# Writing a division in place of its second operand: two attentions, a quantized feed-forward and eight experts on one core

### What does this kernel compute?

```
x = LN(x + linear_attention(x))       # 16 heads, exp features, m = 64
x = LN(x + fp4_feed_forward(x))       # blockwise quantized weights and activations
x = LN(x + softmax_attention(x))      # 16 heads of 16, low-rank keys and values, rotary by head
x = LN(x + experts(x))                # 8 experts, top 2, capacity 160 per group of 4096 tokens
```

```
attn = softmax(q @ k.T / 4);  out = attn @ v;  x + out @ wo.T
```

### Which lines change?

The change has four parts. `oe` writes its product into `den` and not into `Ob`, and `og` sends it from there. So `c1` waits for the multiplication on POOL (`pool_at`) and no longer for the landing of `og`, and `od`, which overwrites `den`, waits for that landing in its place. `FETCH` goes from 13 to 14, which puts the loads of the next group behind `og` on SP. At the start of the experts the chain of the last chunk and its `eb` load come before the weights of experts 4 to 6, and the four tiles of `fo` come six units later. At the end, the first half's scatters come before the second half's mixing.

```
-FETCH = 13
+FETCH = 14
...
-        yield [("yp", g, 1), ("ys", g, 0), ("yn", g, 1), ("ys", g, 1)]
+        yield [("ys", g, 0), ("yp", g, 1), ("yn", g, 1), ("ys", g, 1)]
...
-    plan.extend(("we", e) for e in range(4, 7))
-
     def second():
-        for stages in (("oa",), ("ob", "oc"), ("od",), (), ("oe",), ("og",)):
+        for stages in (("oa",), ("ob", "oc"), ("od",), (), (), ("oe",), ("og",)):
             yield [(stage, 15, 3) for stage in stages]
-        yield [("fl", 60)]
+        yield [("fl", 60), ("we", 4)]
+        for e in (5, 6):
+            yield []
+            yield [("we", e)]
+        yield []
         for T in range(60, 64):
             yield [("fo", T)]
         yield [("we", 7), ("st2", 60), ("ap2", 60)]
...
         def c1(n, qc):
             w.wait_ge(pe_V, at["V", n, 16 * qc + 15])
             x = at["c1", n, qc]
-            w.wait_ge(ld_at, 64 * (x - 1))
+            w.wait_ge(pool_at, x - 1)
             copy(Ob, bank(3)).then_inc(act_Ob, 1)
...
         def oe(n, qc):
-            eng.tensor_tensor(Ob, Ob, den, ALU.mult).then_inc(pool_at, 1)
+            eng.tensor_tensor(den, Ob, den, ALU.mult).then_inc(pool_at, 1)
...
         def od(n, qc):
-            w.wait_ge(pool_at, x - 1)
+            w.wait_ge(ld_at, 64 * (x - 1))
             load(den, rd.unsqueeze(1).to_broadcast([4, 32, 512])).then_inc(ld_den, 16)
...
         def og(n, qc):
-                load(aTb[b % 2][r + 16 * i:r + 16 * i + 16, g // 2, 512 * qc:512 * qc + 512], Ob[32 * i:32 * i + 16, :]).then_inc(ld_at, 16)
+                load(aTb[b % 2][r + 16 * i:r + 16 * i + 16, g // 2, 512 * qc:512 * qc + 512], den[32 * i:32 * i + 16, :]).then_inc(ld_at, 16)
```

### What does the profiler show before the change?

The page is one execution under the profiler, slowest core; times in us unless marked ns, Lnnn a source line. Parts: engine busy times, 40 slices in busy tenths (PEclk is TensorE's granted clock), DMA queues, the critical chain, the costliest instruction groups (busy, mean ns, idle before and its releaser), DMA issues. The chain is left out here.

```text
span 5037.2 us, 65426 instructions
## 1 busy us (share of the span) xinstructions
PE 4547.2 (90%) x25453; PEld 1687.6 (34%) x25456; DVE 3507.7 (70%) x3872; ACT 2783.4 (55%) x5253; POOL 1058.7 (21%) x1003
## 2 busy tenths in 40 slices
PE   5888897899997999999999999999999999999696
PEld 2444443566662222222222222222222232222274
DVE  2344445687787677888676888866888988888132
ACT  1222222233332677787676777766777757778511
POOL 4324232345431111000121110112111001000213
PEclk7899999899997999999999999999999999999898
DMA  2010000002211332111333122223222211221322
GB/s 91 26 51 26 18 18 10 13 26 67 78 49 55 110 93 95 61 46 63 97 99 111 50 80 78 72 98 99 81 72 74 63 66 51 74 71 71 123 64 58
DMA packets 233082, 333.23 MB, mean 66 GB/s; under 512 B 37026, under 2 KB 174308, under 8 KB 230724
## 3 DMA queue, kind: packets, MB, share of 16 engines
q1 hardware_dynamic: 229892, 321.19, 19.5%
q0 software_dynamic: 2880, 7.87, 0.8%
HBM read 221.50 MB, written 98.04 MB: 63 GB/s over the span
## 5 line engine op out<-in xcount | busy, mean ns | idle before, releaser
L1496 DVE TENSOR_REDUCE mx<-ps 128x1 f32<-128x1024 f32 x2048 | 2406.9, 1219 | 568.7 <-PE ps L688 565.3
L1263 ACT ACTIVATE Pb<-ps 128x512 f32<-128x512 f32 x4096 | 2201.4, 597 | 512.7 <-PE ps L688 508.4
L688 PE MATMUL ps<-QS,KS 98*128 98x512 bf16 x4096 | 1269.0, 390 | 107.5 <-ACT Pb L1263 105.7
L688 PE MATMUL ps<-Pb,VA 128*32 128x512 f32 x8192 | 1112.6, 616 | 0.1
L688 PE MATMUL ps<-KM,QM 64*128 64x512 bf16 x4096 | 668.0, 394 | 53.1 <-DVE mx L1496 51.3
L688 PEld LDWEIGHTS ps<-QS,KS 98*128 98x128 bf16 x4096 | 263.4, 98 | 1200.2 <-ACT Pb L1263 1019.9
L688 PEld LDWEIGHTS ps<-KM,QM 64*128 64x128 bf16 x4096 | 178.6, 93 | 611.8 <-issue 357.9
L1825 POOL CAST mrow<-mres 16x128 bf16<-16x128 f32 x64 | 18.1, 282 | 1472.6 <-ACT mres L1092 1472.6
L688 PEld LDWEIGHTS ps<-Pb,VA 128*32 128x32 f32 x8192 | 162.7, 109 | 403.5 <-issue 402.5
L688 PE MATMUL ps<-wdT,hT 128*128 128x256 f32 (+1 forms) x768 | 195.4, 398 | 20.3 <-DVE X L1481 15.3
L1376 DVE TENSOR_TENSOR phi<-ps,ns 128x1024 f32<-128x1024 f32 x64 | 78.2, 1222 | 192.1 <-PE ps L688 191.9
(11 more groups left out here) (251 smaller groups left out, 4510.1 us busy)
## 6 DMA issues: line engine op xcount, KB each, us to landing
QM<-qd SPq DMA_DIRECT2D x128, 256.0 KB
KM<-kd SPq DMA_DIRECT2D x128, 256.0 KB
qd<-parts SPq DMA_DIRECT2D x96, 256.0 KB, 2.8
kd<-parts SPq DMA_DIRECT2D x96, 256.0 KB, 2.7
QS<-qd SPq DMA_DIRECT2D x64, 384.0 KB
KS<-kd SPq DMA_DIRECT2D x64, 384.0 KB
vdr<-vst SPq DMA_DIRECT2D x64, 256.0 KB, 2.5
den<-rd SPq DMA_DIRECT2D x64, 256.0 KB
```

The lines of the kernel that those rows point to most:

```text
L688: return eng.matmul(out, a, b, start=start, stop=stop, skip_group_check=skip)
L1263: eng.activation(Pb[(u - 1) % 9], o, ACT.Exp, bias=0.0, scale=0.25).then_inc(act_A, 1)
L1496: eng.tensor_reduce(mx4[qc % 2][:, 4 * i + q, h:h + 1], o, AX, ALU.max).then_inc(dve_D, 1)
```

### What were the times without the change?

| | |
|---|---|
| Time, median of 3 runs | 5039.09 us (5035.34 to 5047.48) |
| Profiled execution | 5039.01 us, its span 5037.2 us |
| PE busy | 4547.2 us (90%) |
| DVE busy | 3507.7 us (70%) |
| ACT busy | 2783.4 us (55%) |
| POOL busy | 1058.7 us (21%) |
| Mean granted TensorE clock | 0.952 of full speed |
| Second attention, first to last `c1` | 1667.29 to 4736.43 us, 64 chunks |

### What happened to the run time?

The edit saved 2.9% of the run time.

| | before | after |
|---|---|---|
| Median of the runs (4 each, same chip) | 5037.22 us | 4889.5 us |
| Lowest and highest | 5032.03 to 5047.48 | 4885.79 to 4894.76 |
| Profiled execution, its span | 5039.01, 5037.2 | 4890.4, 4888.6 |
| Second attention, first to last `c1` | 3069.14 | 2942.94 |
| Last `c1` to the last expert's copy `er` | 253.62 | 230.60 |

The ratio is 0.9705, with a 95% interval of 0.9687 to 0.9723. The forecast was 4885 us, with a range of 4850 to 4950. The three stretches give 126.2 + 23.0 + 1.5 = 150.7 us. The first copy came 2.1 us later than before, in a part that is not changed, so the span is shorter by 148.6 us.

The account below looks back on a forecast made before the run. The prediction took PE to bound the kernel, without slack in a plain chunk. Gains of 123 (second attention), 29 (start of the experts) and 2.5 (end), 154 us in all, from 5039.0 gave 4885 us, range 4850 to 4950.

Parts of the forecast that it names:

- The copy's wait: Second attention: all 24 waits of ACT's copy for og's landing go, each less 0.15 us of cover; gain 107 us.
- The clock behind the waits: Second attention: PE's half clock after long waits goes too, some 2.1 us each; gain 36 us, bounds 0 and 50.
- New waits and the fetch: Second attention: losses of 12 us for late rows of maxima and 8 us for later KS loads at group starts.
- Second attention: Sum of its gains and losses: 107 + 36 - 12 - 8 = 123 us.
- Start of the experts: PE's 30.92 us wait for the last chunk's results shrinks to some 2 us; gain 29 us, bounds 10 and 33.
- End: Final scatters: five run before the second half's statistics, the last starting about 5 us after the norm; gain 2.5 us.
- Why the copy waited: Second attention: og issued behind four fm transfers and two of fetch; slow QM and KM loads delay what follows; no separate size.
- What comes in its place: Second attention: od waits for nothing, fetch moves behind og (8 us), rows of maxima come late in seven groups (12 us).
- Rival A: Second attention: slow fm loads become the bound, 77 us given back instead of 12; 4950 us, chance 0.26.
- The fetch: Group starts: KS issued behind og and x2d, 5 us lost at group 13 and 3 us at other groups.
- Rival B: Group starts: fetch behind og makes KS some 9 us late in 15 groups, costing 180 us; 5065 us, chance 0.04.
- rival C: Start of the experts: pk or the weights still late, 20 of the 29 us stay; 4905 us, chance 0.08.

Follow-up runs that it names:

- Experiment 1: The kernel before with the division's part alone (oe, og, c1, od), fetch, experts and end as before: 4908.17 us, ratio 0.9744.
- experiment 6: The changed kernel with ACT writing the copy to Ob four or nine times in 16 of 64 chunks, delays without a transfer: 4947.14 us, ratio 0.9816.
- experiment 7: The changed kernel with each group's last head fetched at step 13 and the last chunk's chain further ahead: 4885.85 us, ratio 0.9691.
- experiment 2: The kernel before with FETCH at 14 alone, the copy still waiting for the landing: 4915.91 us, ratio 0.9761.
- experiment 5: The kernel before with each fm load of 64 rows cut into four of 16 rows: 5021.75 us, ratio 0.9965.
- Experiment 9: The changed kernel with two empty units ahead of the routing in the experts' stream: 4890.88 us, ratio 0.971.
- experiment 10: The changed kernel with last heads fetched at 13, last chunk's chain further ahead, routing two units later and fm loads cut in four: 4859.65 us, ratio 0.9649.

### Why was the prediction right, step by step?

| Term, us | predicted | measured |
|---|---|---|
| The copy's wait, as PE sees it (105.7 to 6.4) | 107 | 99.3 |
| The clock behind the waits (PE's busy time; net of the clock behind new waits) | 36 | 37.3 |
| New waits and the fetch (2.9 `QS`, 3.3 more `KS`, 4.4 more for DVE's maxima; without their clock) | -20 | -10.6 |
| Second attention | 123 | 126.2 |
| Start of the experts | 29 | 23.0 |
| End | 2.5 | 1.5 |

**The copy's wait.** The mechanism is as forecast (experiments 1 and 6). The term is 8 us too large: I took 0.15 us of cover for each wait (the part of it that PE doesn't feel) from the length of two chunks, and it is (110.7 - 99.3)/24 = 0.48 over all. The length was the wrong row for it, since it holds some of the slower clock already: PE's idle time in each chunk of the earlier trace rows and the one behind it is 6.74 and 4.13 us, for waits of 7.09 and 4.47, which is a cover of 0.35.

**The clock.** 36 forecast, 37.3 measured, but the two aren't the same thing: the measured figure is net of what the clock lost behind the new waits. The chunk ahead of group 13, before and after:

```profile
4146.08:4196.00 49.92, 46.69 (x274) 12.22 (x273) 42.22 (x56) 35.20 (x66) 6.19 (x12) 1.00 0.11 35
```

```profile
4027.07:4082.38 55.31, 48.74 (x274) 12.29 (x273) 42.80 (x56) 35.21 (x67) 8.70 (x14) 0.94 0.10 32
```

PE is busy 2.05 us longer there, at a clock of 0.94. In the chunk (13, 2) below it is busy 50.85 us, where it takes 46.32 for the same work at the full clock (experiment 7), 4.53 longer. With these 6.6 us the old waits had cost some 44 us of clock, 8 more than forecast, and the new ones cost 10.6 + 6.6 = 17.2 of the 20. So that 37.3 lies so near to 36 is luck. The price of 2.1 us for a long wait was not too high: in each chunk of the earlier trace rows with a wait and the one behind it PE is busy 2.1 and 2.4 us longer than in two plain ones. Experiment 6 gives 1.7, and why it is less was not tried.

**Why the copy waited.** Here the argument was incomplete. It counted the loads of `fetch` ahead of `og` but put the late landing down to the slow `fm` loads; experiment 2 shows that the two loads of `fetch` decided, and experiment 5 leaves open what the slow loads add. Nothing in the sum hung on it.

**What comes in its place.** The plain groups lost less than the 12 us: PE waits 2.9 us for the rows of maxima, 1.5 at most. Rival A's mechanism shows in one chunk, (13, 2), where a load of `eb` was in the queue as well. SP, DVE and PE there, in the order of time:

```profile
4176.06 2.31 SPq L2009 DMA_DIRECT2D pk<-Ob  x1
4178.42 4.75 SPq L2037 DMA_DIRECT2D eb<-x1d  x1
...
4192.45 0.25 DVE L1513 RECIPROCAL pk<-pk 128x16 f32<-128x16 f32 x1 [3.02 <-DMA pk<-Ob]
...
4193.93 0.39 PE L690 MATMUL ps<-KM,QM 64*128 64x512 bf16 x2 [1.98 <-DVE mx L1498]
```

with the window of ten microseconds behind it:

```profile
4193.00:4203.00 10.00, 8.54 (x31) 1.22 (x31) 6.62 (x6) 3.52 (x7) 0.98 (x3) 0.58 0.27 105
```

The 8 KB of `pk` landed 16 us after their issue. DVE waited 3.02 us at the reciprocal, with the reductions of the maxima queued behind it; PE stood 1.98, and the clock fell to 0.58. The chunk took 53.36 us where it had taken 48.32: 5 us for 3. Experiment 1 has it too (53.48), experiment 2 has not (49.08). But a copy that doesn't wait isn't enough for it. In experiment 7 PE stands there even longer,

```profile
4197.37 0.39 PE L694 MATMUL ps<-KM,QM 64*128 64x512 bf16 x2 [2.25 <-DVE mx L1502]
```

and the clock doesn't fall, so that the chunk takes 49.11 us. The window of the chunk in the changed kernel, then in experiment 7:

```profile
4173.13:4226.49 53.36, 50.85 (x274) 13.07 (x273) 39.81 (x43) 35.35 (x67) 2.25 (x4) 0.90 0.28 105
```

```profile
4176.30:4225.41 49.11, 46.32 (x274) 12.34 (x273) 39.78 (x43) 35.33 (x66) 2.25 (x4) 1.00 0.29 104
```

So the half clock follows a wait often, and not always; what decides was not found.

**The fetch.** At group 13 it went as worked out, with `x2d` ahead of the loads (SP and PE):

```profile
4068.72 0.37 SPq L2041 DMA_DIRECT2D x2d<-eb  x1
...
4069.97 0.75 SPq L2000 DMA_DIRECT2D KS<-kd  x1
...
4077.59 1.03 PE L690 MATMUL ps<-QS,KS 98*128 98x512 bf16 x2 [4.65 <-DMA KS<-kd]
```

PE waited 4.65 us against 1.31, and the chunk is 5.4 us longer, against 5 forecast. The 3 us for other groups' starts did not come: there is one wait for `KS` in the list. Rival B falls with it.

**The start of the experts.** This is the step that came short, by 6 us. The chain went as forecast: `pk` landed 18.6 us after the last copy (18.9 by the forecast), and PE started `fo` 30.4 us after it (30.8), so rival C, with `pk` late still, falls. What the step left out is the other side of the move. PE's rows there:

```profile
4642.77 1.16 PE L690 MATMUL ps<-wo,aTb 128*128 128x264 f32 x4 [2.76 <-DMA aTb<-den]
...
4645.94 2.13 PE L690 MATMUL ps<-wo,aTb 128*128 128x264 f32 x4 [1.80 <-DVE L L1520]
...
4667.47 0.69 PE L693 MATMUL ps<-identity,xr 128*128 128x128 f32 x2 [4.11 <-ACT xT L1094]
```

and two windows:

```profile
4642.00:4652.00 10.00, 7.44 (x20) 4.96 (x21) 0.99 (x4) 0.38 (x1) 0.00 (x0) 0.66 0.93 374
...
4662.00:4682.00 20.00, 15.89 (x80) 12.31 (x79) 13.03 (x32) 3.92 (x9) 6.73 (x10) 0.83 0.42 162
```

The units that now run ahead of `fo` had covered the routing behind it. Their absence shows as 4.1 us at `xT`, and the waits before `fo` are 4.6 us where I counted 2. With the clock, PE's busy time here grew by 2.2 us. Experiment 9 shows that the 4.1 us can't be had by the order alone, experiment 10 that they can once the chain comes earlier.

**The end.** The scatters moved as forecast. Rows of POOL and DVE, against the earlier trace rows:

```profile
4866.43 1.31 POOL L1866 DMA_INDIRECT out_y<-xr,tabs  x1 [2.58 <-DVE xr L1343]
...
4874.65 1.70 DVE L1343 TENSOR_SCALAR xr<-xr,mv,rstd 128x256 f32<-128x256 f32 x5 [4.07 <-POOL rstd L1756]
4877.16 1.09 POOL L1866 DMA_INDIRECT out_y<-xr,tabs  x1 [2.55 <-DVE xr L1343]
...
4882.38 0.98 POOL L1866 DMA_INDIRECT out_y<-xr,tabs  x1 [0.30 <-issue]
```

The first scatter behind a norm starts 0.8 us after it, and there are two such starts now, where I had counted nearly none. That accounts for the missing microsecond. The last scatter came 6.0 us after the norm, not 5.

The mechanism of the main term is shown, but that the total was off by only 4.5 us is partly luck, since errors of both signs met: 8, 6 and 1 us of gain too much in the copy's wait, the start of the experts and the end, against 8 us of gain too little in the clock and 3 us of loss too much in the new waits and the fetch. The first copy, 2.1 us late in an unchanged part, adds to it.

### What carries over to other kernels?

Where one engine has no slack, price a wait twice: what it lasts, and the half clock that can follow it, which here cost 1.7 us for a wait of 1.7 us as for one of 4.8, up to 2.4 in the earlier trace rows, and nothing behind one of 2.25. Two cures of one wait don't add: the division elsewhere and the later fetch gave 131 and 124 us alone and no more together, and the second brought a cost of its own at a group's start. Work that is moved ahead of a wait to fill it is taken from behind it; ask what it covered there before counting the gain in full.

### What was not expected of the hardware?

- A wait of PE of 1.69 us was followed by a granted clock of 0.50, 1.2 GHz (experiment 6, the two microseconds from 2112). One of 2.25 us was not: the clock stayed at 1.00 (experiment 7, the chunk from 4176.30).
- An 8 KB load behind loads that run at 105 GB/s landed after 16 us, and SP's own issues took up to 6.0 us each in that stretch, where 0.5 us is common.
- Cut into four loads of 16 rows, the same 256 KB moved at a DMA share of up to 0.87 in place of 0.25, for four issues of 0.46 us in place of one.
